# A two-layer hypergraph convolution on one core: output norms, squares, mask casts and residuals are moved between and within the engines' queues

## The chip, the cores and the metric

The kernel runs on one core of a Trainium2 chip. The metric is the device time of one execution in microseconds; the time of a kernel is the median of its runs. One further execution is taken with the hardware profiler, and all rows below come from it. TensorE, VectorE (DVE), ScalarE (ACT), GpSimd (POOL) and SyncE (SP, which issues the DMAs) each run their own list of instructions in order and wait for one another by semaphores.

## The reference, cut to what matters

There are 8 graphs, each with C = 1024 nodes, D = 256 features and an adjacency matrix of 1024x1024. The hidden layer has 512 features.

```python
H  = (adj != 0)                  # [C, C], 0 or 1
w  = adj[0, :]                   # weights of the hyperedges
Dn = 1 / (H @ w)                 # 0 where the sum is not positive
Be = 1 / H.sum(axis=0)
conv(x, W, b) = Dn * (H @ (Be * (H.T @ (x @ W.T)))) + b
h = relu(conv(x, W1, b1))
h = layer_norm(h) * gamma + beta
y = conv(h, W2, b2) + x
out = layernorm(x + y)           # over the features, no scale or shift
```

## The kernel before, in words

A graph is worked through in six products on TensorE, always in this order:

- u (line 925): H^T times x, 8 blocks of 128 rows, 8 matmuls each;
- v (line 932): H times the scaled u, as the transpose, 4 groups (two blocks of features, two halves of the nodes) of 16 matmuls;
- z (lines 988, 993 and 1004): w1 times v, 8 tiles of 128 hidden features by 512 nodes, each of four main matmuls (z_main) and two correcting ones (z_mix, two tiles later);
- q (line 1039): the hidden layer times w2, 8 node blocks of 4 matmuls, which the profile records as 8. Between the blocks stand two groups of twelve small matmuls (sum_squares, line 1020), which add the squared hidden values over the features, one group for each half of the nodes;
- p (line 1048): H^T times q, 8 blocks of 8 matmuls. The order P_ORDER takes the first four blocks in parts: k from 0 to 3 for all four, then k = 4 and 5, then 6 and 7; the last four blocks follow whole;
- s (line 1065): H times p, in the same order.

The products need more precision than one pass has, so the right sides are split into a high and a low part. For u, q and p, VectorE scales the product from PSUM into `whole` (lines 608 and 771), ScalarE rounds it into the high part (lines 336, 403 and 419), and GpSimd subtracts for the low part (lines 473, 518 and 522). For v there are three: store_v (VectorE, line 662) scales the bank into v_bank, high_v (ScalarE, line 347) makes v_high, and then GpSimd makes v_low (line 482) and VectorE v_mix (mix_v, line 668). z_main needs v_high and v_low of its half, z_mix needs v_mix and the tile as scaled by ScalarE (scale_z, line 367). relu_z (VectorE, line 674) makes the hidden layer.

The variance of the hidden layer comes from the sums of squares: squares (ScalarE, line 383, six tiles; GpSimd, line 491, tiles 3 and 5), added up by add_square (VectorE, lines 742 and 746), and cut into three bf16 parts: first_part (ScalarE, line 357), sum_remainder (GpSimd, line 495), second_part (ScalarE, line 361), third_part (GpSimd, line 500). After sum_squares, VectorE does node_sums (line 751) and, for each pair of node blocks, variance (lines 759 and 762); GpSimd raises the result to −0.5 (power, line 505); VectorE then scales the two blocks of q (store_q, line 771). In GpSimd's list power(0) stands between sum_remainder(1) and third_part(1), and each later power(i) stands ahead of the low parts of its pair.

The body of graph n also does work of its neighbours. For graph n − 1 it norms the output: VectorE's output_stats and output_aggregate (lines 589 and 592), a power on GpSimd (line 467), and output_tiles (VectorE, line 602), in v. For graph n + 1 it casts the mask from adj_sb to bf16 (set_h16, VectorE, line 546, eight casts), turns it by DMA (SyncE, line 218), sums its rows with the weights (row_sum, VectorE, line 564, eight times) and makes H and the parts of x. residual (VectorE, line 728, two halves) sets 2 x + b2 for the end of the graph.

The order is written out by hand in the body of each engine, and every engine runs its body for graph 0, six graphs in a loop, and the last one. SyncE stores the results of graph n − 1 after y_set, pair by pair, and then loads the adjacency blocks 4 to 7 of graph n + 1, each after the cast that frees its slot (h16_set). The last graph is normed at its end, for six of its blocks on ScalarE (lines 437 to 448).

Of the kernel before, what the change touches and what calls it, by code (L numbers as in the profile page):

```python
# [9 lines left out]
ALU = mybir.AluOpType  # L10
# [20 lines left out]

POOL_SQUARES = (3, 5)
# [15 lines left out]
def graph_kernel(nc: bass.Bass, x, adj, w1t, b1, gamma, beta, w2t, b2, out):  # L48
# [18 lines left out]
    with ExitStack() as ctx:  # L67
# [109 lines left out]
        square_scalar, square_pool = sem("square_scalar"), sem("square_pool")  # L177
# [107 lines left out]
        def _(act):  # L285
# [21 lines left out]
            def graph(n, first, last):  # L307
# [42 lines left out]
                for g in range(G - 1):  # L350
                    high_v(g)

# [17 lines left out]
                def square_hidden(t):  # L370
                    h, b = t // HB, t % HB
                    if t in POOL_SQUARES:
                        return
                    act.wait_ge(relu_set, n * T + t + 1)
                    if t == 0:

                        act.wait_ge(v_low_set, n * G + DB)
                        act.wait_ge(v_mix_set, n * G + DB)

                    taken = h * (HB - 1) + (-1, 0, 1, 1)[b]  # L380
                    if taken > 0:
                        act.wait_ge(sqsum_set, n * CH * (HB - 1) + taken)
                    nc.scalar.activation(square[:, b % 2, :], hidT[:, b, h * BANK:(h + 1) * BANK],
                                         ACT.Square).then_inc(square_scalar, 1)
# [48 lines left out]
                if last:  # L433

                    for i in range(JOINED // 2):
                        pair = slice(2 * i, 2 * i + 2)
                        act.wait_ge(mv2_set, n * K + 2 * i + 2)
                        nc.scalar.activation(minus_mean[:, pair], mv2[:, pair, 0], ACT.Copy,
                                             scale=-1.0).then_inc(minus_mean_set, 1)
                        act.wait_ge(minus_mean_set, i + 1)  # L440
                        for j in (2 * i, 2 * i + 1):
                            nc.scalar.activation(resid[:, j, :], resid[:, j, :], ACT.Identity,
                                                 bias=minus_mean[:, j:j + 1]).then_inc(centred, 1)
                        act.wait_ge(rstd2_set, N + i)
                        act.wait_ge(centred, 2 * i + 2)
                        for j in (2 * i, 2 * i + 1):
                            nc.scalar.activation(resid[:, j, :], resid[:, j, :], ACT.Copy,
                                                 scale=rstd2[:, j:j + 1]).then_inc(y_scaled, 1)
# [4 lines left out]
        def _(pool):  # L453
# [16 lines left out]
            def graph(n, first, last):  # L470
# [14 lines left out]
                for h in range(CH):  # L485

                    t = POOL_SQUARES[h]
                    b = t % HB
                    pool.wait_ge(relu_set, n * T + t + 1)
                    pool.wait_ge(sqsum_set, n * CH * (HB - 1) + 2 * h + 1)  # L490
                    nc.gpsimd.tensor_tensor(square[:, b % 2, :], hidT[:, b, h * BANK:(h + 1) * BANK],
                                            hidT[:, b, h * BANK:(h + 1) * BANK], ALU.mult).then_inc(square_pool, 1)
# [50 lines left out]
        def _(dve):  # L543
# [61 lines left out]
            def graph(n, first, last):  # L605
# [93 lines left out]
                else:  # L699
# [13 lines left out]
                    for i in range(PAIRS):  # L713
                        output_tiles((2 * i, 2 * i + 1), n)
                    mix_v(1)
                if not last:
                    set_h16(n + 1, 0)
                if not first:
                    store_v(2)
                if not last:  # L720
                    set_h16(n + 1, 1)
# [10 lines left out]
                def add_square(h, b):  # L732
                    base = n * CH * (HB - 1) + h * (HB - 1)
                    t = h * HB + b
                    for i in ((t - 1, t) if b == 1 else (t,)):
                        if i in POOL_SQUARES:
                            dve.wait_ge(square_pool, n * CH + POOL_SQUARES.index(i) + 1)
                        else:
                            before = sum(k < i for k in POOL_SQUARES)
                            dve.wait_ge(square_scalar, n * (T - len(POOL_SQUARES)) + i - before + 1)  # L740
# [36 lines left out]
                if not last:  # L777
                    set_h16(n + 1, 2)
# [6 lines left out]
                if not last:  # L785
                    set_h16(n + 1, 3)
                add_square(0, 2)
                relu_z(4)
                relu_z(5)
                add_square(0, 3)  # L790
# [5 lines left out]
                if not first:  # L796
                    for i in range(PAIRS):
                        dve.wait_ge(y_out[i], 16 * n)

                node_sums(0)  # L800
                variance(0)
                residual(0)
                store_q(0)
                store_q(1)
                if not last:
                    set_h16(n + 1, 4)
# [4 lines left out]
                store_q(3)  # L811
                node_sums(1)
                variance(2)
                if not last:
                    set_h16(n + 1, 6)
                store_q(4)
                store_q(5)
                residual(1)
                variance(3)
                if not last:  # L820
                    set_h16(n + 1, 7)
                store_q(6)
                store_q(7)
                dve.wait_ge(q_lo, n * K + K)
                if not last:
                    for k in range(3):
                        row_sum(n + 1, k)
                for j in range(K):
# [3 lines left out]
                    if not last and 3 <= j < 7:  # L832
                        row_sum(n + 1, j)
                if not last:
                    dve.wait_ge(p_done, n * K + K)
                    for i in range(PAIRS):
                        even_h(n + 1, 2 * i)
                        x_low(n + 1, i)
                    row_sum(n + 1, 7)
# [32 lines left out]
        def _(pe):  # L872
# [7 lines left out]
            def graph(n, first, last):  # L880
# [143 lines left out]
                for j in range(K):  # L1024
                    if j == 2:
# [70 lines left out]
```

## Time and profile before

| | us |
|---|---|
| median of 3 runs | 749.03 |
| lowest run | 748.40 |
| profiled execution, its own time | 746.76 |
| span of the profiled execution | 745.0 |

Granted clock of TensorE over the span: 0.986 on average, where 1.00 is 2.4 GHz. A row of the profile gives for a group of instructions the engine, the line, the operation, the tiles written and read, and how many there are. In a timeline the first number is the start in us from the start of the span and the second the time until the last instruction of the group was over. Square brackets hold the idle time of the engine ahead of the group, and what ended it. Where the start of an instruction lies before the end of the one in front of it on its engine, the two overlap in the engine's pipeline.

### The profile page before, as it was taken

To read this page: it belongs to the slowest core of one execution; us is meant where nothing else is said; L and a number is where in the kernel's file an instruction comes from. 1 tells how busy PE (TensorE), PEld (TensorE's weight loads), DVE (VectorE), ACT (ScalarE), POOL (GpSimd) and SP (SyncE) were. 2 spreads that over 40 slices of the span, in tenths; PEclk is the share of its full clock that TensorE was granted. 3 is DMA by queue.
4 is the path that set the end of the run, shared out by engine and by line. 5 is a ranking of instruction groups with operands and counts; after the bars stand their busy time and mean duration, and the time that the engine had idled before them with its cause. 6 is when DMAs were issued, how large, how long until landed. Compare 5 with 4: busy or idle time off the path is not lost.

```text
span 745.0 us, 11103 instructions
## 1 busy us (share of the span) xinstructions
PE 703.5 (94%) x3361; PEld 574.6 (77%) x3361; DVE 587.2 (79%) x1225; ACT 352.0 (47%) x704; POOL 377.4 (51%) x388
## 2 busy tenths in 40 slices
PE   8998999989999899998999899998999989999896
PEld 7776878877788787887788677886878868788785
DVE  4878688886889778897788868888687886887734
ACT  6434266433754237442472525725266342654344
POOL 0435564465534654537544474444655455644654
PEclk9999999999999999999999999999999999999998
DMA  8407430476115480163802726037340464011001
GB/s 309 180 29 198 102 126 29 119 137 157 69 28 158 96 223 2 28 197 62 219 0 52 210 59 186 0 95 187 77 148 3 138 141 113 0 29 57 1 1 57
DMA packets 88710, 74.91 MB, mean 101 GB/s; under 512 B 69224, under 2 KB 70128, under 8 KB 88688
## 3 DMA queue, kind: packets, MB, share of 16 engines
q1 hardware_dynamic: 88688, 74.64, 37.4%
q8 instruction: 11, 0.18, 0.1%
q14 instruction: 11, 0.09, 0.0%
HBM read 51.52 MB, written 8.42 MB: 80 GB/s over the span
## 4 chain that ended last, share of the span: by engine, by line
PE 54%; POOL 15%; DVE 14%; issue 11%; ACT 4%; DMA 1%; DVEq 0%; POOLq 0%; SPq 0%; ACTq 0%
PE bank L932 15%; PE bank L925 14%; PE bank L1065 9%; PE bank L1039 6%; POOL feat L518 6%; POOL mid L522 3%; DVE junk L564 3%; POOL rstd L505 2%; DVE sqsum L746 2%; PE bank L993 2%; PE bank L988 2%; PE bank L1048 2%; PE bank L906 2%; DVE sqsum L742 2%; DVE hidT L674 1%
## 5 line engine op out<-in xcount | busy, mean ns | idle before, releaser
L1048 PE MATMUL bank<-feat,H 128*128 128x512 f32 x512 | 123.0, 396 | 3.5 <-POOL feat L518 3.5
L1039 PE MATMUL bank<-w,hidT 128*128 128x257 f32 x512 | 124.3, 400 | 0.0
L1065 PE MATMUL bank<-mid,HT 128*128 128x512 f32 x496 | 116.8, 393 | 4.4 <-POOL mid L522 4.4
L932 PE MATMUL bank<-HT,mid 128*128 128x512 f32 x512 | 118.0, 390 | 0.7 <-issue 0.6
L1048 PEld LDWEIGHTS bank<-feat,H 128*128 128x128 f32 x512 | 95.3, 188 | 28.2 <-POOL feat L518 9.0
L1065 PEld LDWEIGHTS bank<-mid,HT 128*128 128x128 f32 x496 | 92.1, 188 | 27.8 <-POOL mid L522 9.3
L1039 PEld LDWEIGHTS bank<-w,hidT 128*128 128x128 f32 x512 | 101.1, 200 | 16.1
L932 PEld LDWEIGHTS bank<-HT,mid 128*128 128x128 f32 x512 | 95.9, 188 | 21.4 <-issue 1.5
L925 PE MATMUL bank<-feat,H 128*128 128x512 f32 x448 | 102.7, 389 | 0.0
L564 DVE CUSTOM_DVE_ANT_0 junk<-H,w_row 128x1024 f32<-128x1024 bf16 x64 | 85.4, 1334 | 16.2 <-POOL feat L518 12.6
L925 PEld LDWEIGHTS bank<-feat,H 128*128 128x128 f32 x448 | 84.1, 188 | 17.4
L473 POOL TENSOR_TENSOR mid<-whole,mid 128x256 fp32r<-128x256 f32 x64 | 50.5, 796 | 89.3 <-ACT mid L336 87.6
L522 POOL TENSOR_TENSOR mid<-whole,mid 128x256 fp32r<-128x256 f32 x64 | 66.9, 1056 | 53.5 <-ACT mid L419 53.5
L608 DVE SCALAR_TENSOR_TENSOR whole<-bank,binv,scaled_lo 128x256 f32<-128x256 f32 x128 | 60.8, 481 | 28.4 <-ACT scaled_lo L326 10.0
L518 POOL TENSOR_TENSOR feat<-whole,feat 128x256 fp32r<-128x256 f32 x64 | 64.1, 1023 | 25.1 <-ACT feat L403 25.1
L482 POOL TENSOR_TENSOR v_low<-v_bank,v_high 128x512 fp32r<-128x512 f32 x32 | 47.6, 1497 | 43.1 <-ACT v_high L347 43.1
L403 ACT ACTIVATE feat<-whole 128x256 fp32r<-128x256 f32 x64 | 25.9, 417 | 89.3 <-DVE whole L771 89.2
L531 POOL TENSOR_TENSOR add_lo<-scaled_lo,resid 128x256 f32<-128x256 f32 x62 | 45.8, 769 | 42.8 <-ACT scaled_lo L431 38.4
L347 ACT ACTIVATE v_high<-v_bank 128x512 fp32r<-128x512 f32 x32 | 20.2, 632 | 93.3 <-DVE v_bank L662 93.3
L546 DVE TENSOR_SCALAR H<-adj_sb 128x1024 bf16<-128x1024 f32 x64 | 46.3, 725 | 9.3 <-DMA adj_sb<-in_adj 9.3
L771 DVE SCALAR_TENSOR_TENSOR whole<-bank,rstd,bw_row 128x256 f32<-128x256 f32 x64 | 28.1, 480 | 32.3 <-POOL rstd L505 32.3
L419 ACT ACTIVATE mid<-whole 128x256 fp32r<-128x256 f32 x64 | 26.6, 416 | 55.6 <-DVE whole L608 55.6
(97 smaller groups left out, 1106.1 us busy)
## 6 DMA issues: line engine op xcount, KB each, us to landing
adj_sb<-in_adj SPq DMA_DIRECT2D x64, 512.0 KB, 5.2
x_sb<-in_x SPq DMA_DIRECT2D x32, 256.0 KB, 3.7
out<-resid SPq DMA_DIRECT2D x31, 256.0 KB, 2.8
w_row<-in_adj SPq DMA_DIRECT2D x8, 512.0 KB, 4.8
dinv_row<-degrees SPq DMA_DIRECT2D x8, 512.0 KB, 5.2
HT<-H SPq DMA_TRANSPOSE x56, 3.9
w<-in_w2t SPq DMA_DIRECT2D x1, 512.0 KB, 5.9
w<-in_w1t SPq DMA_DIRECT2D x1, 512.0 KB, 6.0
```

Of the source, the lines that this page charges most:

```text
L473: nc.gpsimd.tensor_tensor(mid[:, j, D:2 * D], whole[:, j % 2, :], mid[:, j, 0:D].bitcast(F32), ALU.subtract).then_inc(u_lo, 1)
L482: nc.gpsimd.tensor_tensor(v_low[:, b, h * BANK:(h + 1) * BANK], v_bank[:, g, :], v_high[:, b, h * BANK:(h + 1) * BANK].bitcast(F32), ALU.s ...
L518: nc.gpsimd.tensor_tensor(feat[:, j, D:2 * D], whole[:, j % 2, :], feat[:, j, 0:D].bitcast(F32), ALU.subtract).then_inc(q_lo, 1)
L522: nc.gpsimd.tensor_tensor(mid[:, j, D:2 * D], whole[:, j % 2, :], mid[:, j, 0:D].bitcast(F32), ALU.subtract).then_inc(p_lo, 1)
L546: nc.vector.tensor_scalar(H16[:, k, :], adj_sb[:, k % SLOTS, :], 0.0, None, ALU.not_equal).then_inc(h16_set, 1)
L564: nc.vector.tensor_tensor_reduce(out=junk[:], in0=H16[:, k, :], in1=w_row[:], scale=1.0, scalar=0.0, op0=ALU.mult, op1=ALU.add, accum_out= ...
L608: nc.vector.scalar_tensor_tensor(whole[:, j % 2, :], bank[:, 0:D], binv[:, j:j + 1], scaled_lo[:, j % 2, :], ALU.mult, ALU.add).then_inc(d ...
L925: mm = nc.tensor.matmul(banks[U_BANK[j]][:, :], H[:, k, j * P:(j + 1) * P], feat[:, k, :], start=(k == 0), stop=(k == K - 1))
L932: mm = nc.tensor.matmul(banks[g][:, :], mid[:, k, part * D + b * P:part * D + (b + 1) * P], HT[:, k, h * BANK:(h + 1) * BANK], start=(k == ...
L1039: mm = nc.tensor.matmul(banks[Q_BANK[j]][:, 0:D + 1], hidT[:, b, j * P:(j + 1) * P], w2[:, b, :], start=(b == 0), stop=(b == HB - 1))
L1048: mm = nc.tensor.matmul(banks[P_BANK[j]][:, :], H[:, k, j * P:(j + 1) * P], feat[:, k, :], start=(k == 0), stop=(k == K - 1))
L1065: mm = nc.tensor.matmul(banks[S_BANK[j]][:, :], HT[:, k, j * P:(j + 1) * P], mid[:, k, :], start=(k == 0), stop=(k == K - 1))
```

## The change

- The norms of the ended graph leave VectorE. In v, ahead of high_v(0), ScalarE takes the negated means and subtracts the mean from the eight blocks; after high_v(1) it scales the eight blocks, and then does high_v(2).
- All eight squares are done on ScalarE. GpSimd has none.
- Four casts of the next graph's mask (blocks 0 to 3) now stand in v: 0 and 1 before mix_v(1), 2 before store_v(2), 3 after it. They stood before and behind store_v(2) and in z. Casts 4 to 7 move within q.
- Both residuals stand ahead of node_sums(0) and variance(0). They stood behind variance(0) and behind store_q(5).
- The first two row sums stand behind store_q(7), ahead of the wait for the last low part of q; the third and the following ones move behind combine(3) to combine(6), and the seventh behind the low parts of x. Three stood behind that wait, ahead of combine(0).
- The first sum_squares stands behind q's third block (j = 3) and no longer behind its second.

```diff
@@ scalar @@
-                for g in range(G - 1):
+                if not first:
+                    act.wait_ge(mv2_set, n * K)
+                    nc.scalar.activation(minus_mean[:], mv2[:, :, 0], ACT.Copy, scale=-1.0).then_inc(minus_mean_set, 1)
+                    act.wait_ge(minus_mean_set, n)
+                    for j in range(K):
+                        nc.scalar.activation(resid[:, j, :], resid[:, j, :], ACT.Identity,
+                                             bias=minus_mean[:, j:j + 1]).then_inc(centred, 1)
+                for g in range(DB):
                     high_v(g)
+                if not first:
+                    act.wait_ge(rstd2_set, n)
+                    act.wait_ge(centred, n * K)
+                    for j in range(K):
+                        nc.scalar.activation(resid[:, j, :], resid[:, j, :], ACT.Copy,
+                                             scale=rstd2[:, j:j + 1]).then_inc(y_set, 1)
+                high_v(DB)
...
                 def square_hidden(t):
-                    if t in POOL_SQUARES:
-                        return
...
@@ gpsimd @@
-                for h in range(CH):
-                    t = POOL_SQUARES[h]
...
-                    nc.gpsimd.tensor_tensor(square[:, b % 2, :], hidT[:, b, h * BANK:(h + 1) * BANK],
-                                            hidT[:, b, h * BANK:(h + 1) * BANK], ALU.mult).then_inc(square_pool, 1)
@@ vector @@
                     mix_v(0)
-                    for i in range(PAIRS):
-                        output_tiles((2 * i, 2 * i + 1), n)
+                if not last:
+                    set_h16(n + 1, 0)
+                    set_h16(n + 1, 1)
+                if not first:
                     mix_v(1)
                 if not last:
-                    set_h16(n + 1, 0)
+                    set_h16(n + 1, 2)
                 if not first:
                     store_v(2)
                 if not last:
-                    set_h16(n + 1, 1)
+                    set_h16(n + 1, 3)
                 mix_v(2)
...
                 relu_z(1)
-                if not last:
-                    set_h16(n + 1, 2)
                 relu_z(2)
...
                 relu_z(3)
-                if not last:
-                    set_h16(n + 1, 3)
                 add_square(0, 2)
                 relu_z(4)
+                add_square(0, 3)
                 relu_z(5)
-                add_square(0, 3)
                 relu_z(6)
...
+                residual(0)
+                residual(1)
                 node_sums(0)
                 variance(0)
-                residual(0)
+                if not last:
+                    set_h16(n + 1, 4)
                 store_q(0)
                 store_q(1)
-                if not last:
-                    set_h16(n + 1, 4)
                 variance(1)
                 if not last:
                     set_h16(n + 1, 5)
                 store_q(2)
                 store_q(3)
+                if not last:
+                    set_h16(n + 1, 6)
                 node_sums(1)
                 variance(2)
                 if not last:
-                    set_h16(n + 1, 6)
+                    set_h16(n + 1, 7)
                 store_q(4)
                 store_q(5)
-                residual(1)
                 variance(3)
-                if not last:
-                    set_h16(n + 1, 7)
                 store_q(6)
                 store_q(7)
+                if not last:
+                    for k in range(2):
+                        row_sum(n + 1, k)
                 dve.wait_ge(q_lo, n * K + K)
-                if not last:
-                    for k in range(3):
-                        row_sum(n + 1, k)
                 for j in range(K):
...
                     if not last and 3 <= j < 7:
-                        row_sum(n + 1, j)
+                        row_sum(n + 1, j - 1)
...
                         x_low(n + 1, i)
+                    row_sum(n + 1, 6)
                     row_sum(n + 1, 7)
@@ tensor @@
                 for j in range(K):
-                    if j == 2:
+                    if j == 3:
                         sum_squares(0)
```

## Rows read from the trace of the kernel before

**Rows 1.** The page: engines' busy time and share; the chain by engine.

```profile
PE 703.5 (94%) x3361; PEld 574.6 (77%) x3361; DVE 587.2 (79%) x1225; ACT 352.0 (47%) x704; POOL 377.4 (51%) x388
...
PE 54%; POOL 15%; DVE 14%; issue 11%; ACT 4%; DMA 1%; DVEq 0%; POOLq 0%; SPq 0%; ACTq 0%
```

**Rows 2.** Timeline of TensorE, one graph: q, sums, p, s.

```profile
331.74 3.64 PE L1039 MATMUL bank<-w,hidT 128*128 128x257 f32 x16
...
338.08 0.47 PE L1020 MATMUL bank<-ones,parts 128*128 128x1 bf16 x12 [2.70 <-POOL parts L500]
...
338.41 8.74 PE L1039 MATMUL bank<-w,hidT 128*128 128x257 f32 x32
...
357.06 9.14 PE L1048 MATMUL bank<-feat,H 128*128 128x512 f32 x39 [0.19 <-POOL feat L518]
...
372.66 2.58 PE L1065 MATMUL bank<-mid,HT 128*128 128x512 f32 x10 [0.64 <-POOL mid L522]
```

**Rows 3.** Timeline of TensorE, two graphs earlier: q and p.

```profile
158.62 7.20 PE L1039 MATMUL bank<-w,hidT 128*128 128x257 f32 x32
...
177.23 9.13 PE L1048 MATMUL bank<-feat,H 128*128 128x512 f32 x39 [0.19 <-POOL feat L518]
```

**Rows 4.** Windows: busy us by engine, PEclk, DMA share, GB/s.

```profile
core 0: us, PE busy (x) PEld busy (x) DVE busy (x) ACT busy (x) POOL busy (x), PEclk, DMA share, GB/s
...
339.00:340.00 1.00, 1.00 (x4) 0.81 (x3) 0.96 (x4) 0.31 (x1) 0.61 (x1) 0.50 1.10 213
```

**Rows 5.** Single lines: duration of one in ns, min/median/max.

```profile
L564 DVE CUSTOM_DVE_ANT_0 junk<-H,w_row x64: 1216/1347/1743, 21.3 to 647.0; 128x1024 f32<-128x1024 bf16 x64
...
L522 POOL TENSOR_TENSOR mid<-whole,mid x64: 736/808/1724, 92.5 to 725.1; 128x256 fp32r<-128x256 f32 x64
...
L482 POOL TENSOR_TENSOR v_low<-v_bank,v_high x32: 1287/1440/1806, 48.0 to 682.8; 128x512 fp32r<-128x512 f32 x32
...
L546 DVE TENSOR_SCALAR H<-adj_sb x64: 675/682/1641, 6.6 to 622.3; 128x1024 bf16<-128x1024 f32 x64
...
L728 DVE SCALAR_TENSOR_TENSOR resid<-x_sb,b_row x16: 1212/1216/2187, 70.0 to 708.7; 128x1024 f32<-128x1024 f32 x16
...
L495 POOL TENSOR_TENSOR sqsum<-sqsum,parts x16: 1152/1157/1181, 64.5 to 698.7; 128x512 f32<-128x512 f32 x16
...
L505 POOL TENSOR_TENSOR rstd<-veps,half x32: 686/700/1692, 71.1 to 711.2; 128x2 f32<-128x2 f32 x32
...
L491 POOL TENSOR_TENSOR square<-hidT x16: 1038/1040/2021, 60.5 to 692.2; 128x512 f32<-128x512 f32 x16
...
L383 ACT ACTIVATE square<-hidT x48: 612/629/635, 56.8 to 696.1; 128x512 f32<-128x512 f32 x48
```

**Rows 6.** Timelines of VectorE and GpSimd, mid parts of p.

```profile
364.07 1.74 DVE L564 CUSTOM_DVE_ANT_0 junk<-H,w_row 128x1024 f32<-128x1024 bf16 x1
...
363.98 2.43 POOL L522 TENSOR_TENSOR mid<-whole,mid 128x256 fp32r<-128x256 f32 x2 [0.35 <-ACT mid L419]
```

**Rows 7.** Timelines: VectorE and TensorE in v and z; ScalarE at the end.

```profile
312.51 0.17 DVE L592 BATCH_NORM_AGGREGATE mv<-stats 128x2 f32<-128x6 f32 x1
...
320.64 0.68 DVE L662 TENSOR_TENSOR v_bank<-bank,dinv_row 128x512 f32<-128x512 f32 x1
...
323.46 0.62 PE L1004 MATMUL bank<-v_mix,w_mix 128*128 128x512 f32 x2
...
735.04 0.91 ACT L442 ACTIVATE resid<-resid,minus_mean 128x256 f32<-128x256 f32 x2
```

**Rows 8.** Timelines of VectorE and GpSimd in q, to combine(0).

```profile
337.36 1.21 DVE L746 TENSOR_TENSOR sqsum<-sqsum,square 128x512 f32<-128x512 f32 x1 [0.34 <-ACT square L383]
...
340.54 1.68 POOL L505 TENSOR_TENSOR rstd<-veps,half 128x2 f32<-128x2 f32 x1
...
354.56 0.88 DVE L771 SCALAR_TENSOR_TENSOR whole<-bank,rstd,bw_row 128x256 f32<-128x256 f32 x2 [1.29 <-POOL rstd L505]
...
355.58 1.43 POOL L518 TENSOR_TENSOR feat<-whole,feat 128x256 fp32r<-128x256 f32 x2 [1.05 <-ACT feat L403]
...
361.18 0.87 DVE L608 SCALAR_TENSOR_TENSOR whole<-bank,binv,scaled_lo 128x256 f32<-128x256 f32 x2
```

More of the change, by code:

```diff
@@ L30 @@
 LAG = 2
-POOL_SQUARES = (3, 5)
 SPLIT = 4096.0
@@ L176, in graph_kernel @@
         relu_set, sqsum_set = sem("relu_set"), sem("sqsum_set")
-        square_scalar, square_pool = sem("square_scalar"), sem("square_pool")
+        square_set = sem("square_set")
         sum_first, sum_rest, sum_second, sum_third = (sem("sum_first"), sem("sum_rest"), sem("sum_second"),
@@ L383, in square_hidden @@
                     nc.scalar.activation(square[:, b % 2, :], hidT[:, b, h * BANK:(h + 1) * BANK],
-                                         ACT.Square).then_inc(square_scalar, 1)
+                                         ACT.Square).then_inc(square_set, 1)
                 scale_z(0)
@@ L439, in graph @@
                                              scale=-1.0).then_inc(minus_mean_set, 1)
-                        act.wait_ge(minus_mean_set, i + 1)
+                        act.wait_ge(minus_mean_set, N + i)
                         for j in (2 * i, 2 * i + 1):
@@ L444, in graph @@
                         act.wait_ge(rstd2_set, N + i)
-                        act.wait_ge(centred, 2 * i + 2)
+                        act.wait_ge(centred, n * K + 2 * i + 2)
                         for j in (2 * i, 2 * i + 1):
@@ L484, in graph @@
                                             ALU.subtract).then_inc(v_low_set, 1)
-                for h in range(CH):
-                    t = POOL_SQUARES[h]
-                    b = t % HB
-                    pool.wait_ge(relu_set, n * T + t + 1)
-                    pool.wait_ge(sqsum_set, n * CH * (HB - 1) + 2 * h + 1)
-                    nc.gpsimd.tensor_tensor(square[:, b % 2, :], hidT[:, b, h * BANK:(h + 1) * BANK],
-                                            hidT[:, b, h * BANK:(h + 1) * BANK], ALU.mult).then_inc(square_pool, 1)
                 def sum_remainder(h):
@@ L733, in add_square @@
                     base = n * CH * (HB - 1) + h * (HB - 1)
[L734 to L740, printed above, removed]
+                    dve.wait_ge(square_set, n * T + h * HB + b + 1)
                     if b == 1:
```

## The prediction

> **What bounds the kernel now.** I read the page's engine shares first, then one graph of the middle in the timelines, then single lines. TensorE is busy 94% of the span, and the chain that ended last is 54% TensorE, but GpSimd and VectorE hold 29% of it [rows 1]. So TensorE sets most of the period, and something else a piece of it. The timeline of TensorE shows which piece [rows 2]: in the graph that I follow (its second layer's product q starts at 331.74) there is a wait of 2.70 us for the first sums of squares, then q at half speed, then 0.19 at the 26th matmul of p, and 0.64 in s. The last two return in every graph of the middle.
>
> The large wait is not what it seems. In three of the eight graphs the q stage behind it runs at full clock, 7.20 us for 32 matmuls (one of the three in [rows 3]); in the other five part of it runs at half, 8.74 in [rows 2] and the others within 0.2 of that, with a granted clock of 0.50 [rows 4], which is the lower of the two levels, 1.2 GHz. Yet the 39 last matmuls of p start equally late in both kinds: 177.23 − 158.62 = 18.6 us after those 32 began, and 357.06 − 338.41 = 18.6. From the one to the other, two graphs on, are 179.8, so the period is 89.9 whatever the clock did. In the fast kind p waits instead. What releases them is GpSimd's last low part of q (line 518). I call that moment T; it is 357.05 here, 25.3 after q's start. **T minus the start of q, plus the wait in s, is what a change here can alter.** Whatever only lets TensorE reach p sooner is lost at T.
>
> The second thing to see is that VectorE and GpSimd exclude each other. A row sum (line 564) takes 1.22 us alone, a low part (line 522) 0.74 [rows 5]; side by side the one takes 1.74 and two of the others 2.43 [rows 6]: each waits until the other's instruction is over, and between two GpSimd instructions back to back the waiting VectorE one gets in. The same is seen for casts of H (675 ns alone, up to 1641), residuals (1212 to 2187) and powers (686 to 1692) [rows 5]. Operations on PSUM (store_q, combine) keep their 0.48 beside GpSimd.
>
> **The change, part by part** (the same graph; TensorE runs the rest of s, u and v without waits, so the start of z is fixed to that of s).
>
> *Norms on ScalarE.* The last aggregate ends at 312.68 [rows 7]. Then minus_mean (0.23) and 8 centring passes, two of which took 0.91, so 0.41 a step: 8 × 0.41 + 0.09 = 3.4, to 316.3. Only then does v_high(0) follow, over at 316.9 where now nothing stands in front of it, v_high(1) at 317.4, then 8 scalings to 320.7. That is in time for v_high(2), which can't start before store_v(2) is over. VectorE loses 8 tiles (line 602), but mix_v(0) now waits until 316.9 for v_high(0), so part of what it saves is idle time.
>
> *Four casts in v.* From 316.9 VectorE has mix_v(0), cast, cast, mix_v(1), cast ahead of store_v(2), each about 0.6 in the exclusive state, and GpSimd has two v_low of 1.2, which now fall just there. They take turns: 0.6+1.2+0.6+1.2+0.6+0.6+0.6 = 5.4, so store_v(2) starts at 322.3, against 320.64 [rows 7]. ScalarE's scale_z(0) stands behind v_high(2): 1.7 later, over at 324.2, while the first z_mix is due at 323.46. A wait of about 0.7, and store_v(3), equally late, adds 0.6 before the second z_mix. The ends for this: 0 if the turns don't fall so, 2.7 if GpSimd gets in ahead of mix_v(2) too (one more v_low, 1.2). I take 1.4, near the sum. The casts cost nothing in z any longer, but z had the room: 6 × 0.227 = 1.36 us a tile (0.227 from p's 39 matmuls), for 1.2 of VectorE's work.
>
> *Squares on ScalarE.* Two squares of 1.04 on GpSimd become two of 0.63 [rows 5], 0.53 apart. The waits for a buffer, counted from q's start: square 5 ends at 0.85; its sum waits for sum_remainder(0) until 1.5 and ends at 2.15; square 6 ends at 2.75, second_part at 3.3, third_part at 4.55; the last sum waits for it and ends at 5.2; now it is 6.8 (337.36 + 1.21 in [rows 8]). Gain 1.6. ScalarE has then 1.2 us of work for each tile's 1.36: covered.
>
> *Both residuals ahead of the variances.* Residual, sum_remainder(1) of GpSimd (1.16), residual in turn: 3 × 1.15 = 3.45 in front of node_sums(0), which so falls 8.65 after q's start, then 0.8 to veps, 0.5 of a cast that power(0) has to wait for, power 0.70: 10.65 against 10.5 now (340.54 + 1.68 in [rows 8]). So the 1.6 is given back: +0.2. Bounds: −1.0 (both residuals before GpSimd asks) and +0.5. Later the second residual is missing beside low parts 4 and 5 (line 728 beside line 518), but casts 5 and 7 hold a power by 0.6 each, and cast 6 a low part by 0.5. From the end of power(0) to that of power(3) it is 12.3 now (342.2 to 354.5, where store_q(6) starts). Bare, it would be third_part 1.15, two low parts 1.5, three powers 2.1, and twice 2.5 (1.05 for store_q and the high part, 1.45 for two low parts): 9.75; with the casts 11.4. I take −0.9; bounds −2.5 (bare) and +0.5.
>
> *First sums behind q's third tile.* TensorE does q2 (1.8) instead of waiting. The wait goes, the half clock with it. What is late next is T, so this is worth nothing on the path by itself.
>
> *Two row sums behind store_q(7), ahead of the wait for the last low part.* This is the part with a sure price. VectorE is free when store_q(7) ends (354.56 + 0.80 = 355.36), GpSimd asks for low part 6 only at 355.58 [rows 8], having waited for ScalarE. The row sum is first: 1.15 us; low part 6; the second row sum has been waiting by then and gets in, as at 364.07 [rows 6]: 1.15 more; then low part 7. T is later by 2 × 1.15 − 0.22 = 2.05 us. Bounds: 0 and 2.3. In return combine(0), which stood behind three row sums (361.18 [rows 8], 4.1 after T), follows T within a us, and the wait of 0.64 in s goes: −0.65.
>
> **Sum for a graph of the middle:** +1.4 + 0.2 − 0.9 + 2.05 − 0.65 = +2.1. Six of them: 12.6. Graph 0 has no norms: 0.2 − 0.9 + 2.05 − 0.6 = +0.8. The last has no casts and no row sums: about −0.8. Together +12.6.
>
> **The clock.** p has now to wait at k = 6 and k = 7: its first 24 matmuls are through some 1.9 us before low part 6 comes, then after one matmul another 1.6 pass. That is as much idle time as the 2.70 after which the clock fell in five of eight graphs, at 8.74 − 7.20 = 1.54 us each, and here everything behind it is on the path. Between none of seven graphs and all: 0 to 10.8; I take half: 5.4.
> The Trainium skill, "TensorE: Matmul & The Clock Gate", section "What's actually happening" in its Part 1, holds that for modelling the ramp costs less than 1% of a typical span. By it this term would stay under 7.5 us; the rows of this case already show 7.7 (five times 1.54), 1.0%, and allow 10.8.
>
> The profiled execution took 746.76 (span 745.0); + 12.6 + 5.4 = 764.8. The median of the runs shown is 749.03, 2.3 above it. **I forecast 767.** Own range 757 to 777.
>
> **Rivals.**
> 1. *The clock stays up.* Same schedule without the 5.4: 761.7. For it: three graphs with a wait of 2.70 kept it, and a matmul breaks the new one. Within 2%.
> 2. *v hides its delay.* If the turns in v fall otherwise, or scale_z has more room than I see, 1.4 goes, and 0.5 to 1 with it from the later stages: 6 × 2 less: about 752. For it: in the rows z_mix waits nowhere in this graph. Against it: the sum of 5.4 has no slack in it.
> 3. *Row sums don't hold back low parts* (ScalarE's high part could come first, or GpSimd wins the turn) and v is hidden: per graph 0.2 − 0.9 − 0.65 = −1.35, some 8 × 1.35: 738. Decides at T: if T comes no later after q's start than now, the kernel is faster. Were GpSimd's chain bare as well (−2.5), TensorE would bind: its waits in a graph are 2.70 + 0.19 + 0.64 and the half clock's 1.54, 5.1, of which some 3.2 could go: 8 × 3.2 = 26, 723. For it: GpSimd is busy 51% of the span and loses two squares a graph. Against it: 355.36 comes before 355.58.
>
> **Chances.** Forecast 0.40, rival 1 0.17, rival 2 0.20, rival 3 0.15 (738) and 0.05 for its end at 723, worse than 777 0.03. A measurement can tell about 2% (15 us, so 734 and 764) from no change. Slower by over 2%: three quarters of the forecast, a third of rival 1, and the tail: 0.40. Faster: the end of rival 3 and a part of its middle: 0.12. Within: 0.48. Range 737 to 777.
>
> **What would show it.** In the profile after: store_v(2) 1.7 later against z's first matmuls; idle of TensorE before the first and second z_mix; power(0) waiting on a cast; a row sum starting before low part 6, and low parts 6 and 7 of 1.7 and 1.8 us in place of 0.7; 39 matmuls of p starting 27 to 28 us after q instead of 25.3, behind a wait for GpSimd; no wait in s; half clock at the end of p's first bank. It is wrong if T comes no later than now after q, or if row sums and low parts run side by side at their bare lengths.

## The result, and the profile after

The changed kernel takes 763.37 us (median of 4 runs, 761.14 to 764.39) against 748.71 for the kernel before: ratio 1.0194, 95% interval 1.0165 to 1.0223, so slower by about 2%; as the interval includes 1.02, the direction is sure, and whether it is more than 2% is not. The forecast was 767, with a range of 737 to 777. Ratios leave out executions more than 1.5% above the fastest of their kernel: one of the kernel before (1167.86 us) and five of the ten of "v back" below. The profiled execution took 763.31, its span 761.4 (before: 746.76 and 745.0), 16.4 us more. The page of the profile after, engines and chain:

```profile
PE 715.8 (94%) x3361; PEld 573.8 (75%) x3361; DVE 573.1 (75%) x1169; ACT 406.2 (53%) x839; POOL 355.7 (47%) x372
...
POOL 27%; issue 25%; PE 22%; DVE 15%; ACT 9%; DMA 1%; POOLq 0%; DVEq 0%; ACTq 0%; SPq 0%
...
L1044 PE MATMUL bank<-feat,H 128*128 128x512 f32 x512 | 138.5, 425 | 21.9 <-POOL feat L521 20.8
```

TensorE is as busy in share as before, but in the chain that ended last its share has dropped from 54% to 22%, and GpSimd's has risen from 15 to 27% [rows 1]: more of the period hangs on hand-overs. The waits for the sums, 21.5 us in all before by the groups of lines, are down to 4.8; matmuls of p, which waited 3.5, now wait 21.9, nearly all of it for low parts. One wait took the place of the other.

The same graph as in [rows 2], TensorE's timeline, with its first z matmul ahead:

```profile
327.78 0.62 PE L984 MATMUL bank<-v_high,w_high 128*128 128x512 f32 x2
...
340.52 5.38 PE L1035 MATMUL bank<-w,hidT 128*128 128x257 f32 x24
...
352.17 0.45 PE L1016 MATMUL bank<-ones,parts 128*128 128x1 bf16 x12 [0.66 <-POOL parts L503]
...
357.54 5.52 PE L1044 MATMUL bank<-feat,H 128*128 128x512 f32 x21 [0.21 <-POOL feat L521]
...
364.47 0.50 PE L1044 MATMUL bank<-feat,H 128*128 128x512 f32 x1 [1.41 <-POOL feat L521]
...
366.13 10.76 PE L1044 MATMUL bank<-feat,H 128*128 128x512 f32 x39 [1.16 <-POOL feat L521]
...
376.73 3.56 PE L1061 MATMUL bank<-mid,HT 128*128 128x512 f32 x15
```

The wait for the first sums (2.70) is gone; the second sums cost 0.66. p reaches its 25th matmul long before low part 6 and waits 1.41 and, after that one matmul, 1.16 more. T, the start of the 39 last matmuls, lies 366.13 − 340.52 = 25.6 after q's start (25.3 before). And those 39 take 10.76 in place of 9.14. The windows behind T show why; columns as in [rows 4]:

```profile
366.00:367.00 1.00, 0.87 (x4) 0.74 (x5) 0.00 (x0) 0.33 (x1) 0.08 (x1) 0.99 0.94 242
...
368.00:369.00 1.00, 1.00 (x3) 0.72 (x3) 0.12 (x1) 1.00 (x4) 0.74 (x2) 0.50 0.77 295
```

A granted clock of 0.50, so 1.2 GHz, follows the two waits. Over the whole span the mean is hardly lower than before, 0.983 for 0.986: what has changed is where the clock falls. In the kernel before it fell in q, ahead of T, where the middle graphs' periods show no cost; now it falls behind T.

From the starts of the products in TensorE's timelines, the length of each stage (us; the middle graphs are the six of the loop, their mean where they differ):

| | z | q | p | s | sum of the four |
|---|---|---|---|---|---|
| before, graph 0 | 13.6 | 18.9 | 15.4 | 15.4 | 63.3 |
| after, graph 0 | 15.0 | 15.8 | 18.8 | 14.5 | 64.1 |
| before, middle | 11.0 | 18.4 | 15.8 | 15.6 | 60.9 |
| after, middle | 12.75 | 15.8 | 20.6 | 14.5 | 63.7 |
| before, last | 11.0 | 17.1 | 14.9 | | |
| after, last | 11.0 | 14.9 | 16.1 | | |

u and v are 14.5 in all of the middle. Unrounded, a middle graph is 2.77 longer: z lost 1.75, q and p together 2.12, s gained 1.10. Six of them, 0.8 for graph 0 and −1.0 for the last make 16.4, the whole difference of the spans.

VectorE, GpSimd and ScalarE in v and z answer to [rows 7]; TensorE's first z matmul here is at 327.78 (7.04 later than in the trace before):

```profile
320.00 3.31 ACT L354 ACTIVATE resid<-resid,minus_mean 128x256 f32<-128x256 f32 x8
...
323.86 0.69 DVE L671 SCALAR_TENSOR_TENSOR v_mix<-v_high,v_bank 128x512 fp32r<-128x512 f32 x1 [2.44 <-ACT v_high L345]
...
324.47 3.49 DVE L549 TENSOR_SCALAR H<-adj_sb 128x1024 bf16<-128x1024 f32 x2
...
323.90 3.50 POOL L493 TENSOR_TENSOR v_low<-v_bank,v_high 128x512 fp32r<-128x512 f32 x2 [2.25 <-ACT v_high L345]
...
329.08 0.68 DVE L665 TENSOR_TENSOR v_bank<-bank,dinv_row 128x512 f32<-128x512 f32 x1
...
331.12 0.70 PE L1000 MATMUL bank<-v_mix,w_mix 128*128 128x512 f32 x2 [0.46 <-ACT bank L380]
...
333.02 0.73 PE L1000 MATMUL bank<-v_mix,w_mix 128*128 128x512 f32 x2 [0.27 <-ACT bank L380]
```

The eight centring passes end at 323.3, v_high(0) and (1) follow, mix_v(0) waits 2.44 for them. Then two casts take 3.49 together, 1.79 and 1.78 each, where one alone takes 0.68, and GpSimd's two v_low 1.80 and 1.74, where one alone takes 1.29 [rows 5]: the two engines take turns. store_v(2) starts 1.30 after z's first matmul; in the trace before, z began at 320.74, 0.10 behind it. That is 1.4 of lateness. The first two z_mix then wait for scale_z.

The end of q answers to [rows 8]:

```profile
348.93 0.15 DVE L750 TENSOR_SCALAR meansq<-bank 128x4 f32<-128x4 f32 x1
...
349.88 1.11 POOL L508 TENSOR_TENSOR rstd<-veps,half 128x2 f32<-128x2 f32 x1 [1.95 <-DVE veps L761]
...
361.10 0.69 POOL L508 TENSOR_TENSOR rstd<-veps,half 128x2 f32<-128x2 f32 x1
...
361.83 0.88 DVE L770 SCALAR_TENSOR_TENSOR whole<-bank,rstd,bw_row 128x256 f32<-128x256 f32 x2 [1.36 <-POOL rstd L508]
...
362.62 1.22 DVE L567 CUSTOM_DVE_ANT_0 junk<-H,w_row 128x1024 f32<-128x1024 bf16 x1
...
363.99 1.51 DVE L567 CUSTOM_DVE_ANT_0 junk<-H,w_row 128x1024 f32<-128x1024 bf16 x1
...
362.84 3.24 POOL L521 TENSOR_TENSOR feat<-whole,feat 128x256 fp32r<-128x256 f32 x2 [1.05 <-ACT feat L414]
...
367.24 0.88 DVE L611 SCALAR_TENSOR_TENSOR whole<-bank,binv,scaled_lo 128x256 f32<-128x256 f32 x2 [1.74 <-ACT scaled_lo L422]
```

The row sum starts at 362.62, low part 6 asks at 362.84, and the pair of low parts takes 3.24 (1.58 and 1.70 each) where it took 1.43 in [rows 8]. combine(0) starts 1.1 after T, 4.1 before.

### The profile page after: what moved, and what is told of

It reads as the page before. It is cut to its first block, busy times and chain, and to the rows that moved or that the text cites. A ratio compares the mean times of both kernels' runs of the same rounds, so it can differ in the third digit from the quotient of the medians.

```text
span 761.4 us, 11140 instructions
## 1 busy us (share of the span) xinstructions
PE 715.8 (94%) x3361; PEld 573.8 (75%) x3361; DVE 573.1 (75%) x1169; ACT 406.2 (53%) x839; POOL 355.7 (47%) x372
## 4 chain that ended last, share of the span: by engine, by line
POOL 27%; issue 25%; PE 22%; DVE 15%; ACT 9%; DMA 1%; POOLq 0%; DVEq 0%; ACTq 0%; SPq 0%
POOL feat L521 7%; PE bank L1044 7%; POOL add_lo L534 5%; POOL v_low L493 5%; POOL mid L484 5%; POOL rstd L508 4%; PE bank L928 3%; DVE resid L733 3%; DVE junk L567 3%; ACT H L286 3%; PE bank L1061 2%; PE bank L989 2%; PE bank L921 2%; ACT square L394 2%; DVE whole L770 2%
## 5 line engine op out<-in xcount | busy, mean ns | idle before, releaser
L1044 PE MATMUL bank<-feat,H 128*128 128x512 f32 x512 | 138.5, 425 | 21.9 <-POOL feat L521 20.8
L1035 PE MATMUL bank<-w,hidT 128*128 128x257 f32 x512 | 116.6, 382 | 0.0
L921 PE MATMUL bank<-feat,H 128*128 128x512 f32 x448 | 102.7, 389 | 0.0
L611 DVE SCALAR_TENSOR_TENSOR whole<-bank,binv,scaled_lo 128x256 f32<-128x256 f32 x128 | 61.3, 481 | 49.5 <-ACT scaled_lo L422 21.9
L484 POOL TENSOR_TENSOR mid<-whole,mid 128x256 fp32r<-128x256 f32 x64 | 50.5, 795 | 94.9 <-ACT mid L334 94.9
L567 DVE CUSTOM_DVE_ANT_0 junk<-H,w_row 128x1024 f32<-128x1024 bf16 x64 | 92.1, 1440 | 2.4 <-DMA w_row<-in_adj 0.2
L525 POOL TENSOR_TENSOR mid<-whole,mid 128x256 fp32r<-128x256 f32 x64 | 51.3, 806 | 55.6 <-ACT mid L430 55.1
L493 POOL TENSOR_TENSOR v_low<-v_bank,v_high 128x512 fp32r<-128x512 f32 x32 | 55.1, 1734 | 47.2 <-ACT v_high L345 47.2
L534 POOL TENSOR_TENSOR add_lo<-scaled_lo,resid 128x256 f32<-128x256 f32 x62 | 52.8, 879 | 46.6 <-ACT scaled_lo L442 42.1
L549 DVE TENSOR_SCALAR H<-adj_sb 128x1024 bf16<-128x1024 f32 x64 | 57.2, 905 | 10.1 <-DMA adj_sb<-in_adj 10.1
L422 ACT ACTIVATE scaled_lo<-bank,binv 128x256 f32<-128x256 f32 x64 | 30.3, 473 | 62.5 <-PE bank L1044 61.9
L677 DVE TENSOR_SCALAR hidT<-bank 128x512 f32<-128x512 f32 x64 | 43.1, 684 | 14.4 <-PE bank L1000 13.7
L498 POOL TENSOR_TENSOR sqsum<-sqsum,parts 128x512 f32<-128x512 f32 x16 | 20.1, 1255 | 68.9 <-ACT parts L370 68.9
```

The costliest lines, as they stand in the source:

```text
L484: nc.gpsimd.tensor_tensor(mid[:, j, D:2 * D], whole[:, j % 2, :], mid[:, j, 0:D].bitcast(F32), ALU.subtract).then_inc(u_lo, 1)
L493: nc.gpsimd.tensor_tensor(v_low[:, b, h * BANK:(h + 1) * BANK], v_bank[:, g, :], v_high[:, b, h * BANK:(h + 1) * BANK].bitcast(F32), ALU.s ...
L534: nc.gpsimd.tensor_tensor(add_lo[:, j % 2, :], scaled_lo[:, j % 2, :], resid[:, j, :], ALU.add).then_inc(s_resid, 1)
L549: nc.vector.tensor_scalar(H16[:, k, :], adj_sb[:, k % SLOTS, :], 0.0, None, ALU.not_equal).then_inc(h16_set, 1)
L567: nc.vector.tensor_tensor_reduce(out=junk[:], in0=H16[:, k, :], in1=w_row[:], scale=1.0, scalar=0.0, op0=ALU.mult, op1=ALU.add, accum_out= ...
L611: nc.vector.scalar_tensor_tensor(whole[:, j % 2, :], bank[:, 0:D], binv[:, j:j + 1], scaled_lo[:, j % 2, :], ALU.mult, ALU.add).then_inc(d ...
```

## The experiments

All kernels run on one chip with the kernel before beside them; ratios are against it (749.3, 749.4 and 748.8 in the three groups of runs). From here on I write T for its distance from q's start.

**Row sums back.** The changed kernel, with three row sums again behind the wait for the last low part:

```diff
                 store_q(7)
-                if not last:
-                    for k in range(2):
-                        row_sum(n + 1, k)
                 dve.wait_ge(q_lo, n * K + K)
+                if not last:
+                    for k in range(3):
+                        row_sum(n + 1, k)
```

> The changed kernel with its row sums put back behind the wait for the last low part of q (three there, ahead of combine(0)). Theory (two row sums hold GpSimd's low parts 6 and 7, and the wait that this makes in p costs the clock): the 39 last matmuls of p start 1.8 us earlier after q's start (23.8 in place of 25.6), they run at full clock (9.1 in place of 10.8), and the wait in s comes back (+1.1): 2.3 us less in each of seven graphs, 747 us. Rival (row sums and low parts do not matter, T is late because of v and the casts): no change, 763.

Measured 747.05, ratio 0.997 (0.9956 to 0.9984). TensorE, from q to the 39 matmuls of p:

```profile
333.51 5.38 PE L1034 MATMUL bank<-w,hidT 128*128 128x257 f32 x24
...
357.33 9.18 PE L1043 MATMUL bank<-feat,H 128*128 128x512 f32 x39 [0.19 <-POOL feat L521]
```

T is 357.33 − 333.51 = 23.8, the 39 take 9.18, the mean clock is 0.999, and s takes 15.6 again. So the two row sums are 1.8 us of T, and without them the clock does not fall behind T. The rival, no change, is out.

**v back.** The changed kernel with the norms on VectorE and casts 0 to 3 at their old places:

```diff
                     mix_v(0)
-                if not last:
-                    set_h16(n + 1, 0)
-                    set_h16(n + 1, 1)
-                if not first:
-                    mix_v(1)
-                if not last:
-                    set_h16(n + 1, 2)
+                    for i in range(PAIRS):
+                        output_tiles((2 * i, 2 * i + 1), n)
+                    mix_v(1)
+                if not last:
+                    set_h16(n + 1, 0)
...
```

> The changed kernel with v and z as before: norms on VectorE, casts 0 to 3 at their old places. Theory (v makes VectorE late, scale_z follows it, TensorE waits in z): z takes 11.0 us in place of 12.75, six graphs: about 753. Rival (the two casts that return to z delay the squares, and T comes as much later): z is short, T minus q's start grows by 1 or more, 760 to 763.

Measured 752.44 as the median of all ten executions, ratio 0.9977 (0.9943 to 1.0012). z takes 11.0 in every middle graph, and T is still late:

```profile
334.35 5.38 PE L1022 MATMUL bank<-w,hidT 128*128 128x257 f32 x24
...
358.31 0.49 PE L1031 MATMUL bank<-feat,H 128*128 128x512 f32 x1 [1.40 <-POOL feat L506]
...
359.97 10.47 PE L1031 MATMUL bank<-feat,H 128*128 128x512 f32 x39 [1.17 <-POOL feat L506]
```

T is 359.97 − 334.35 = 25.6, unchanged, so the rival is out. Its ten executions spread from 742.75 to 756.67, far more than those of any other experiment here, and the time follows the mean granted clock: 0.996 at 742.75, 0.990 at 744.08, 0.981 to 0.986 from 748.98 to 750.99, 0.975 to 0.978 from 753.89 on. In the one that was profiled (753.89) p takes from 20.1 to 21.7 us in the six graphs. So that the median met the forecast of 753 says little. The next run prices v and z better, as the clock is at 0.995 or more in all executions on both sides of it. Why this kernel spreads and the changed one, with the same waits in p, does not (761.14 to 764.39) stays open.

**Both back.** Squares, residuals, casts 4 to 7 and the sums' place are what remains of the change:

> Both undone, so that only the squares on ScalarE, both residuals ahead of the variances, casts 4 to 7 and the first sums behind q's third tile stand against the kernel before. Theory (the parts add): 763.4 less 16 less 10.6, 737, and T comes 1.5 us earlier after q than in the kernel before. Rival (v's delay is what made the squares' chain look short against q's start, so that T minus q's start is again 25.3): 747 to 749.

Measured 737.14, ratio 0.9834 (0.98 to 0.9868). The parts add: from start of q to start of q a middle graph takes 92.5 us in the changed kernel, 90.1 with the row sums back, 90.8 with v back (in the graphs whose 39 matmuls take 10.8, as they do in the changed kernel) and 88.4 with both. Savings of 2.35 and 1.7 make 4.1. That the total meets 737 to a tenth is chance, since the time up to graph 0's first z matmul alone lies anywhere between 48.1 and 49.9 in the profiles here.

```profile
329.25 5.38 PE L1021 MATMUL bank<-w,hidT 128*128 128x257 f32 x24
...
353.06 9.18 PE L1030 MATMUL bank<-feat,H 128*128 128x512 f32 x39 [0.19 <-POOL feat L506]
...
368.65 9.14 PE L1047 MATMUL bank<-mid,HT 128*128 128x512 f32 x39 [0.64 <-POOL mid L510]
```

T is 353.06 − 329.25 = 23.8, 1.5 less than before, and the wait of 0.64 in s stands as in [rows 2]. So the change holds a gain of 12 us and two losses, of 26 together (16.3 from the row sums, 9.9 from v and z).

**Fillers.** Is it the waits in p that cost the clock? This is the changed kernel with matmuls whose results nobody uses in those waits:

```diff
+                        if j == 0 and k >= EARLY:
+                            for _ in range(6 if k == EARLY else 5):
+                                nc.tensor.matmul(banks[P_BANK[4]][:, :], H[:, 0, 0:P], feat[:, 0, :],
+                                                 start=True, stop=True)
                         if j < 2:
                             pe.wait_ge(q_lo, n * K + k + 1)
```

> The changed kernel with eleven matmuls more in each graph, six ahead of p's wait for low part 6 and five ahead of that for low part 7; they write a bank that nothing reads before it is overwritten, and fill most of the two waits. Theory (TensorE's clock falls because of these waits): T stays at 25.6 to 25.9 after q's start, the granted clock stays 1.0 behind it, p's 39 matmuls take 9.1 in place of 10.8: 1.6 less in six or seven graphs, about 752. Rival (the clock fell for another reason, or the fillers only move T): 763 or more.

Measured 754.3, ratio 1.0065 (1.0043 to 1.0087).

```profile
358.59 1.52 PE L1044 MATMUL bank<-feat,H 128*128 128x512 f32 x6
...
360.51 1.33 PE L1044 MATMUL bank<-feat,H 128*128 128x512 f32 x5
...
361.85 9.13 PE L1048 MATMUL bank<-feat,H 128*128 128x512 f32 x39
```

```profile
363.00:364.00 1.00, 1.00 (x6) 0.83 (x5) 0.85 (x2) 0.84 (x3) 0.02 (x1) 1.00 0.86 186
```

T stays at 361.85 − 336.20 = 25.65 (q starts at 336.20 in this trace), the 39 take 9.13 at a granted clock of 1.00. The middle graphs' p is 18.8 in place of 20.6. The last graph, which had only short waits, pays 1.2 for the eleven matmuls (p 17.3 for 16.1), which is about half of what the total lies above the 752 of the forecast. Nine microseconds of this kernel came back by giving TensorE more to do.

**Row sums alone**, on the kernel before:

> The kernel before with the row sums alone moved as in the change. Theory: T comes 1.8 us later after q (27.1 in place of 25.3), the wait in s (1.1) goes, and the two waits in p let the clock fall as in the changed kernel: between +0.7 a graph (clock up) and +2.3 (clock down in seven graphs): 754 to 765, I take 762. Rival (the two row sums only collide with low parts in the changed kernel's timing): 741 to 749.

Measured 764.13, ratio 1.0194 (1.0173 to 1.0214), just as much as the whole change.

```profile
338.60 3.64 PE L1040 MATMUL bank<-w,hidT 128*128 128x257 f32 x16
...
365.69 10.75 PE L1049 MATMUL bank<-feat,H 128*128 128x512 f32 x39 [1.16 <-POOL feat L518]
```

T is 365.69 − 338.60 = 27.1, s 14.5, and the clock falls behind the sums in all eight graphs (q takes 18.8 to 19.2) and again behind T in all but the last. That the row sums alone cost as much as the whole change is no contradiction: the rest of the change loses 10 us in z and gains 12 at T.

**Residuals back**, on the 737 us kernel:

> The kernel with both undone (737 us), and the residuals too at their old places (behind variance(0) and behind store_q(5)). Theory (a residual costs GpSimd about 1.1 us wherever it stands in q, so the move is worth nothing, and the gain of 1.5 us a graph is that of the squares): 735 to 739. Rival (the gain is that of the residuals): T minus q's start back at 25.3, 749.

Measured 731.14, ratio 0.976 (0.9741 to 0.9779). This I had wrong: the residuals' move is not worth nothing, it costs about 5 us. By the stages it is 0.65 in each of seven graphs and 0.3 in the last, 4.9 together; the spans of the two profiles differ by 6.3, and the rest of that lies ahead of graph 0's z.

```profile
325.74 5.38 PE L1021 MATMUL bank<-w,hidT 128*128 128x257 f32 x24
...
331.44 0.16 DVE L733 TENSOR_SCALAR meansq<-bank 128x4 f32<-128x4 f32 x1 [0.42 <-PE bank L1002]
...
333.09 1.69 POOL L493 TENSOR_TENSOR rstd<-veps,half 128x2 f32<-128x2 f32 x1
...
348.90 9.14 PE L1030 MATMUL bank<-feat,H 128*128 128x512 f32 x39 [0.19 <-POOL feat L506]
```

T is 348.90 − 325.74 = 23.15, 0.65 less. Behind variance(0), the residual makes power(0) take 1.69, but node_sums(0) starts 5.7 after q's start in place of 8.4. The same instruction in the 737 us kernel, whose q starts at 329.25:

```profile
337.67 0.15 DVE L733 TENSOR_SCALAR meansq<-bank 128x4 f32<-128x4 f32 x1
```

So power(0) ends 1.4 earlier after q's start. Part of that is given back at the second residual, which stands beside low parts 4 and 5 again: the pair takes 2.28, in place of 1.45.

**Squares back on GpSimd**, on the 737 us kernel:

> The kernel with both undone (737 us), and squares 3 and 5 again on GpSimd. Theory (the squares give the 1.5 us): the last add_square ends 1.5 later after q's start, T comes at 25.3, 747 to 749. Rival (the squares are not worth anything): 737.

Measured 748.67, ratio 0.9993 (0.9981 to 1.0004).

```profile
333.88 5.38 PE L1038 MATMUL bank<-w,hidT 128*128 128x257 f32 x24
...
359.33 9.14 PE L1047 MATMUL bank<-feat,H 128*128 128x512 f32 x39 [0.20 <-POOL feat L517]
```

T is 359.33 − 333.88 = 25.45, 1.65 later, so the squares are worth 11.5 us, nearly the net gain of 12. The rest of what stands in this kernel comes to nothing together, but not part by part: the residuals' move costs 0.65 a graph, and what makes up for it, some 0.5, is in the casts 4 to 7, the place of the first sums and that of one add_square, which no run takes apart.

**Norms alone and casts alone**, both on the kernel with its row sums back (747 us). The first leaves the norms on ScalarE, the second the four casts in v.

> The changed kernel with its row sums back (747 us) and casts 0 to 3 back too; the norms stay on ScalarE. Theory (only norms and casts together make store_v(2) late: with the norms alone mix_v(0), two v_low, mix_v(1) and one cast stand ahead of it, 0.5 us late, within scale_z's room): z takes 11.0 to 11.2, about 737. Rival (the wait for v_high(0) behind eight centring passes is enough): z stays at 12.3 or more, 744 to 747.

Measured 736.67, ratio 0.9833 (0.9811 to 0.9855); z takes 11.1, so the rival is out.

> The changed kernel with its row sums back (747 us) and the norms back on VectorE; the four casts stay in v. Theory (8 tiles until 319.5, then two casts, mix_v(1) and a third ahead of store_v(2): about 1.3 late): z takes 11.5 to 12.0, 740 to 743. Rival (the casts cost nothing in v): 11.0 and 737.

Measured 745.74, ratio 0.996 (0.9948 to 0.9972); z takes 12.5, more than I had expected. VectorE's store_v(2) and TensorE's two waits in that kernel:

```profile
321.67 0.68 DVE L650 TENSOR_TENSOR v_bank<-bank,dinv_row 128x512 f32<-128x512 f32 x1
...
323.72 0.70 PE L986 MATMUL bank<-v_mix,w_mix 128*128 128x512 f32 x2 [0.26 <-ACT bank L365]
...
325.62 0.74 PE L986 MATMUL bank<-v_mix,w_mix 128*128 128x512 f32 x2 [0.29 <-ACT bank L365]
```

z starts at 320.57 in this trace, so store_v(2) is 1.2 late, near the 1.3 that I had worked out; but z loses 1.5, more than I had put on a lateness of that size. So the casts make nearly all of z's loss (1.5 of 1.75), the norms 0.1 by themselves.

**Row sums spread**, on the 737 us kernel:

```diff
                 dve.wait_ge(q_lo, n * K + K)
                 if not last:
-                    for k in range(3):
-                        row_sum(n + 1, k)
+                    row_sum(n + 1, 0)
...
-                    if not last and 3 <= j < 7:
-                        row_sum(n + 1, j)
+                    if not last and j >= 3:
+                        row_sum(n + 1, j - 2)
...
+                    row_sum(n + 1, 6)
                     row_sum(n + 1, 7)
```

> The kernel with both undone (737 us), with one row sum in place of three between the wait for the last low part and combine(0), five behind combine(3) to combine(7), and two at the end. Theory (the wait in s comes from combine(0) standing behind three row sums): s takes 14.5 in place of 15.6, T stays at 23.8: 1.1 less in seven graphs, 729.5. Rival (the row sums at the end delay the last stage of s and the start of u): u waits, 735 or more.

Measured 729.08, ratio 0.973 (0.9711 to 0.9749). s takes 14.5 in all seven graphs, T stays, and u waits nowhere (14.5 as before), so the rival is out.

**What paid, together**, and then casts 6 and 7 behind T:

> What paid in the runs so far: all squares on ScalarE, the first sums behind q's third tile, residuals, norms and casts 0 to 3 as before, the row sums spread (one ahead of combine(0), two at the end). Theory (the parts add): 731.1 less 7.7 is 723.5. Rival (with T earlier, another wait takes its place in s or u): 727 or more.

Measured 723.86, ratio 0.9667 (0.9645 to 0.9689).

> As the one before, with casts 6 and 7 behind the wait for the last low part in place of the one row sum, and three row sums at the end. Theory (each cast in q holds a power or a low part by 0.35 to 0.6): T 0.75 earlier after q's start, 718.5. Rival (turning and x come later, u waits, or three row sums at the end are too many): 723 or more.

```diff
-                if not last:
-                    set_h16(n + 1, 6)
                 node_sums(1)
                 variance(2)
-                if not last:
-                    set_h16(n + 1, 7)
...
                 dve.wait_ge(q_lo, n * K + K)
                 if not last:
-                    row_sum(n + 1, 0)
+                    set_h16(n + 1, 6)
+                    set_h16(n + 1, 7)
...
                     if not last and j >= 3:
-                        row_sum(n + 1, j - 2)
+                        row_sum(n + 1, j - 3)
...
+                    row_sum(n + 1, 5)
                     row_sum(n + 1, 6)
                     row_sum(n + 1, 7)
```

Measured 718.46, ratio 0.959 (0.9568 to 0.9612), faster than both kernels. Its page and the 39 matmuls (the window cuts off the last nine):

```profile
PE 698.0 (97%) x3361; PEld 571.0 (80%) x3361; DVE 579.0 (81%) x1225; ACT 361.9 (50%) x720; POOL 362.4 (51%) x372
...
320.86 5.38 PE L1021 MATMUL bank<-w,hidT 128*128 128x257 f32 x24
...
343.19 7.11 PE L1030 MATMUL bank<-feat,H 128*128 128x512 f32 x30 [0.20 <-POOL feat L506]
```

T is 343.19 − 320.86 = 22.3, 0.8 less than the 23.15 of the run before it (0.75 forecast), and TensorE is busy 97% of the span.

## Why the prediction was right, and where not

The direction came out, and so did the mechanism: two row sums that hold low parts 6 and 7, a late store_v(2), and a clock that falls at the new waits. That 767 lies so near to 763 is in part luck. Against the terms of the sum, for a graph of the middle where nothing else is said:

| term | forecast | measured |
|---|---|---|
| v and z | +1.4 | +1.75 (z 12.75 for 11.0) |
| squares, residuals and casts up to power(3) | −0.7 | −1.5 (T 23.8 with both parts back, 25.3 before) |
| two row sums ahead of low parts 6 and 7 | +2.05 | +1.8 (25.6 for 23.8) |
| wait in s | −0.65 | −1.1 (15.6 to 14.5) |
| sum | +2.1 | +0.95 |
| graph 0 | +0.8 | +0.8 |
| last graph | −0.8 | −1.0 |
| clock, all graphs | +5.4 | +10.9 |

The measured column gives 6 × 0.95 + 0.8 − 1.0 + 10.9 = 16.4, the spans' difference; the forecast had 18.0. Two mis-sized terms stood against each other: the stages came 7.1 us below their forecast (5.5 for 12.6), the clock 5.5 above. Graph 0's +0.8 agrees by luck as well. The forecast made it of T (+1.35) and the wait in s; measured are +1.4 in z, where I had nothing, +0.2 in q and p, and −0.9 in s.

T came 0.3 later than before. The sum's own terms gave 1.35, and the 27 to 28 us after q's start that I named as a sign does not even follow from them (25.3 + 1.35 is 26.65). Two smaller slips change nothing: 2 × 1.15 − 0.22 is 2.08, not 2.05, and rival 2's 6 × 2 less than 767 is 755, not 752.

*The clock* fell in all six middle graphs (39 matmuls in 10.7 or 10.8, once 12.0, in place of 9.1) and not in graph 0, although its waits there are the same 1.40 and 1.16; why not there stays open. "Half of seven" was too low. The fillers show that these waits cause the fall. The lower clock costs 10.9 us, 1.4% of the span of 761.4. The Trainium skill puts the ramp at under 1% of a typical span for modelling ("TensorE: Matmul & The Clock Gate", "What's actually happening"). The trace does not agree with that.

My sentence that the period before is 89.9 "whatever the clock did" holds for the graphs of that trace. Over the 48 executions of the kernel before that ran beside the experiments, those at a mean granted clock of 0.986 took 746.8 to 748.6 us and those at 0.974 or less 750.0 to 752.2, so not all of the clock was slack in every execution.

*Power(0) to power(3)*, from end to end, took 361.1 + 0.7 − 351.0 = 10.8, not 11.4. Cast 5 held a low part by 0.5 (I had a power, by 0.6), cast 6 one by 0.3 (0.5) and cast 7 power(2) by 0.4 (0.6): casts 6 and 7 had begun before GpSimd asked. The move of the residuals, which I had netted against the squares at +0.2, is by itself a loss of 0.65 a graph.

*The wait in s* was read as 0.64, the idle time of the one wait in [rows 2]. But idle time is counted from the end of the matmul in front, and a matmul of s (0.39) lasts longer than the 0.227 from one start to the next. From start to start that wait is 1.11, so it costs 0.89; two smaller delays just ahead of it and behind it add 0.16. The stage's length would have told (15.6 for 64 matmuls of 0.227).

*v.* The lateness of store_v(2) was 1.4, not 1.7, and it cost more than I had thought; and I had named norms and casts together, where the casts alone do it. Taking the norms off VectorE bought nothing (736.67 with them on ScalarE, 737.14 with them on VectorE): its free time fell where it waited for v_high(0).

Rival 1 (the clock stays up) is refuted by the trace, and the mean granted clock of all four executions, 0.977 to 0.983, fits that; rival 2 is refuted by z's 12.75, rival 3 by low parts 6 and 7. The point that rival 3 named, T, does decide: in every kernel here with T under 25.3 and no loss in z the time fell below that of before.

## What to carry to other kernels

When a tuned kernel shows a large wait on its busiest engine, compare iterations in which the wait or its after-effects differ: if the period doesn't follow, the wait is slack, and the instruction that ends last further down is the one to move. Work that is put into an engine's idle time is not free if its instructions and those of the engine that is being waited for hold each other up, as VectorE's row sums and GpSimd's low parts do here; put it behind the wait, however idle the engine looks. And test the parts of a bundle apart: here a gain of 12 us lay under losses of 26, and for these three the parts added up to a tenth of a microsecond a graph. The bundle of 12 in turn hid a loss of 5.

## What the runs showed of the hardware

In the changed kernel a wait of 1.4 us, one matmul and 1.2 us more were enough for the granted clock to fall to 0.50 in 6 of 7 graphs, and it cost about 1.6 us each time, once 2.9. Eleven matmuls without use in those gaps kept it at 1.00. A single wait of 2.5 to 2.9 us in q was followed by 0.50 in five of eight graphs of the kernel before, and in all eight with the row sums alone moved. One kernel's executions, from 742.8 to 756.7 us, were longer where their mean granted clock was lower (0.996 for the shortest, 0.975 to 0.978 for the five longest).

Instructions of VectorE and GpSimd that overlap in time took turns: a cast 1.79 beside a v_low of 1.80, where they take 0.68 and 1.29 alone, and low parts of 1.58 and 1.70 beside two row sums, where one alone takes 0.74.
